# A gated recurrence on Trainium2: the state's low part from a scan, the kept part as (z-1)*h on VectorE

## The chip, the cores and the metric

The kernel runs on the 8 cores of one Trainium2 chip. The 128 sequences are split, 16 to a core, and the cores never speak to each other. The metric is the time on the device in microseconds of the slowest core. All times below are microseconds unless ns is written.

## The reference

A gated recurrent layer of width 256 runs over 64 steps of a sequence; its states are added to its input. `video` is a condition that is the same for all steps, x has the shape (128, 64, 256), and all is float32.

```python
vz = video @ C_z + b_z            # vr, vh likewise
xz = einsum('btd,de->bte', seq, W_z)   # xr, xh likewise
def step(h, xs):
    z = sigmoid(xzt + h @ U_z + vz)
    r = sigmoid(xrt + h @ U_r + vr)
    hh = tanh(xht + r * h @ U + vh)
    h_new = (1.0 - z) * h + z * hh
    return (h_new, h_new)
x = x + transposed states of scan(step, h0 = 0)
```

## The kernel before

Each core keeps features on the 128 partitions. A value of one step is 128 x 32: two halves of the 256 features (NC = 2) times 16 sequences (B). All sums before a gate are gathered in six banks of PSUM (`pre`, one for each gate R, Z, H and for each parity of a chunk of 16 steps). ScalarE seeds a bank with the constant part v, TensorE adds the projections of x for the whole chunk as fillers between steps (`project`, `PRODUCTS`, `FILLERS`: 36 products over 15 steps), and each step adds its products with the state.

Precision is kept by splitting. Every U is split in two f16 parts, `u_hi` and `u_lo`; the state, multiplied by 4096 (`STATE`), into `h_hi` and `h_lo`, and r*h into `rh_hi` and `rh_lo`. A product with U is then high*high, low*high and high*low. The W products of x are split alike in a 32-bit format (`x_hi`, `x_lo`).

The high parts are made from guesses, so that their products can start before the exact gate is known. `hh_guess` is the tanh of sums with the high part of r*h alone, and gives `h_hi`; `r_guess` is the r gate from `h_hi` alone, and gives `rh_hi` of the next step. The exact values then come in as `rh_lo` and `h_lo`, the difference between the exact value and the high part that was used; any high part is right as long as the low part belongs to it.

The order on each engine is the order in which the code is written; semaphores join the engines. An instruction carries one wait; a second one becomes an instruction of its own ahead of it, which waits for the semaphore named last in the code. For step t:

- ScalarE (lines 519 to 562): r (L524, into PSUM), keep = sigmoid(-sum) = 1 - z (L528), z (L529), hh_guess (L533), hh (L544, into PSUM), then what is due of the longer copies (seed L474, x_hi L466), r_guess (L558). Every fourth step two copies of 128x128 (`seed_guess`, L488) open the sums of the guesses.
- VectorE (lines 645 to 695; nearly all instructions have the line of `combine`, L629): rh = r*h, rh_lo = rh - rh_hi, s = keep*h, q_guess = z*hh_guess, h_hi = s + q_guess, hi_less_s = h_hi - s, q = z*hh, h_lo = q - hi_less_s, h_all = s + q (the new state), rh_hi = r_guess*h_hi; every fourth step the result of four steps (y_sb, L642), and on four steps of a chunk a piece of x_lo (L687). In a profile `frames` is the tile that holds rh_hi, h_hi and h_lo, with zeros beside them.
- TensorE (lines 426 to 456): on rh_hi the guess sums of H (L332), then its products with u_hi and u_lo (L324), one filler (L354), on rh_lo its products (L316), the other fillers; on h_hi the guess sums of R, R with u_hi and u_lo, Z with u_hi, then on h_lo the R products (L316), Z with u_lo, Z with h_lo (L324). The last 15 steps have a product of zeros as a filler (L365).

## Time and profile before

| | us |
|---|---|
| median of 3 runs | 149.92 |
| lowest and highest run | 149.33, 150.26 |
| the profiled execution's own time | 149.62 |
| its span, first to last instruction, slowest core | 147.8 |
| spans of the 8 cores | 145.5 to 147.8 |

The profile is one execution, seen on its slowest core (core 3). The span leaves out what lies before the first and behind the last instruction, here 1.8. In a timeline each row is one instruction, or several alike; its length runs from its start to its end, and starts on VectorE and ScalarE may overlap the end of the row before. "idle before" names who ended a wait.

### The profile page before, as it was taken

The page shows a single profiled execution, that of the slowest core. Times are in us where ns is not written, and L with a number is a line of the kernel's source. Part 1 is how long each engine was busy: PE and PEld are TensorE (multiplying, and loading weights), DVE is VectorE, ACT ScalarE, POOL GpSimd, SP SyncE. Part 2 cuts the span into 40 slices and gives each one's busy share as a digit, 9 for nine tenths or more (in the row PEclk, how much of TensorE's full clock was granted, in tenths as well). Part 3 has the DMA queues.
Part 4 walks back from the last instruction along what each step waited for, and adds up shares of the span by engine and source line. Part 5 has one row for each costly group of instructions (what it writes and reads, how often), then busy time and mean ns, then how long its engine had stood idle before and what let it go on. Part 6 is the DMA issues. An engine that isn't in the chain of part 4 may idle for free.

```text
span 147.8 us, 7218 instructions; the slowest of 8 cores (145.5 to 147.8 us)
## 1 busy us (share of the span) xinstructions
PE 137.5 (93%) x2967; PEld 111.5 (75%) x2967; DVE 112.6 (76%) x680; ACT 76.1 (51%) x430; POOL 3.5 (2%) x7
## 2 busy tenths in 40 slices
PE   7579999999999999999999999999999899998982
PEld 2268998878888878788888788888887667776661
DVE  0543738888787888888788888887887878787873
ACT  3034346655555576555546566554545454545451
POOL 1007000000000000000000000000000000000000
PEclk9965599999999999999999999999999999999999
DMA  4998000000000020000000100000000100000100
GB/s 120 220 279 297 11 0 4 9 4 0 4 4 0 7 75 0 4 7 0 7 4 0 71 9 0 7 4 7 0 4 4 73 4 4 0 4 0 62 4 18
DMA packets 2913, 4.94 MB, mean 33 GB/s; under 512 B 704, under 2 KB 832, under 8 KB 2880
## 3 DMA queue, kind: packets, MB, share of 16 engines
q1 hardware_dynamic: 2880, 4.48, 9.8%
q8 instruction: 23, 0.38, 1.1%
q14 instruction: 10, 0.08, 0.2%
HBM read 3.43 MB, written 1.05 MB: 30 GB/s over the span
## 4 chain that ended last, share of the span: by engine, by line
PE 80%; DVE 7%; DMA 4%; ACT 3%; issue 2%; SPq 1%; DVEq 0%
PE pre L324 25%; PE pre L354 18%; PE pre L316 17%; PE r_ps L332 9%; PE hh_ps L332 5%; DMA c_raw<-c 4%; PE pre L365 3%; DVE rh L629 2%; DVE rh_lo L629 2%; PE hh_ps L373 2%; ACT r_ps L524 2%; DVE frames L629 1%; PE r_ps L373 1%; SPq L280 1%; ACT x_hi L466 0%
## 5 line engine op out<-in xcount | busy, mean ns | idle before, releaser
L324 PE MATMUL pre<-frames,u_hi 128*128 128x48 f16 x1008 | 60.3, 183 | 0.0
L324 PE MATMUL pre<-frames,u_lo 128*128 128x48 f16 x756 | 48.7, 183 | 0.0
L324 PEld LDWEIGHTS pre<-frames,u_hi 128*128 128x128 f16 x1008 | 43.2, 96 | 0.0
L324 PEld LDWEIGHTS pre<-frames,u_lo 128*128 128x128 f16 x756 | 32.4, 96 | 0.0
L544 ACT ACTIVATE hh_ps<-pre 128x32 f32<-128x32 f32 x64 | 11.7, 182 | 23.1 <-PE pre L316 21.2
L558 ACT ACTIVATE r_guess<-r_ps 128x32 f32<-128x32 f32 x62 | 12.2, 198 | 15.2 <-PE r_ps L332 15.2
L524 ACT ACTIVATE r_ps<-pre 128x32 f32<-128x32 f32 x63 | 11.5, 182 | 15.8 <-PE pre L316 14.4
L316 PE MATMUL pre<-rh_lo,u_hi 128*128 128x16 f16 x252 | 16.3, 173 | 3.1 <-DVE rh_lo L629 2.8
L316 PEld LDWEIGHTS pre<-rh_lo,u_hi 128*128 128x128 f16 x252 | 10.4, 96 | 10.9 <-DVE rh_lo L629 8.8
L332 PEld LDWEIGHTS r_ps<-frames,u_hi 128*128 128x128 f16 x248 | 10.5, 96 | 10.5 <-DVE frames L629 4.1
L629 DVE SCALAR_TENSOR_TENSOR rh<-r_ps,h_all 128x32 f32<-128x32 f32 x63 | 12.0, 191 | 7.5 <-ACT r_ps L524 6.5
L332 PE MATMUL r_ps<-frames,u_hi 128*128 128x48 f16 x248 | 16.6, 185 | 1.1 <-DVE frames L629 0.5
L332 PE MATMUL hh_ps<-frames,u_hi 128*128 128x48 f16 x248 | 16.9, 186 | 0.2 <-DVE frames L629 0.2
L316 PE MATMUL pre<-frames,u_hi 128*128 128x16 f16 x252 | 16.2, 173 | 0.0
L629 DVE SCALAR_TENSOR_TENSOR frames<-r_guess,frames 128x32 f16<-128x32 f32 x62 | 11.9, 192 | 4.2 <-ACT r_guess L558 1.2
L354 PE MATMUL pre<-x_lo,w_hi 128*128 128x256 f32 x48 | 14.8, 353 | 0.0
L354 PE MATMUL pre<-x_hi,w_lo 128*128 128x256 f32 x48 | 14.0, 347 | 0.0
L354 PE MATMUL pre<-x_hi,w_hi 128*128 128x256 f32 x48 | 13.8, 355 | 0.0
L629 DVE SCALAR_TENSOR_TENSOR rh_lo<-rh,frames 128x32 f16<-128x32 f32 x63 | 12.1, 192 | 2.2
L629 DVE SCALAR_TENSOR_TENSOR frames<-q,hi_less_s 128x32 f16<-128x32 f32 x62 | 11.9, 192 | 2.1
L629 DVE SCALAR_TENSOR_TENSOR frames<-s,q_guess 128x32 f16<-128x32 f32 x62 | 11.9, 192 | 2.1
L528 ACT ACTIVATE keep<-pre 128x32 f32<-128x32 f32 x63 | 12.4, 197 | 2.2
(60 smaller groups left out, 201.3 us busy)
## 6 DMA issues: line engine op xcount, KB each, us to landing
x_sb<-x_t SPq DMA_DIRECT2D x4, 256.0 KB, 8.5
u_raw<-u SPq DMA_DIRECT2D x3, 256.0 KB, 3.7
c_raw<-c SPq DMA_DIRECT2D x3, 256.0 KB, 6.2
w_raw<-w SPq DMA_DIRECT2D x3, 256.0 KB, 7.7
...
```

The source lines that it names most:

```text
L280: sp.dma_start(u_raw[:, g], u_all[g]).then_inc(u_loaded[g], 16)
L316: mm = nc.tensor.matmul(sums(t, g)[:, m], weights[:, g, k, m * P:(m + 1) * P], moving[:, k], start=False, stop=last and k == NC - 1, skip_ ...
L324: mm = nc.tensor.matmul(out_wide, weights[:, g, k, m * P:(m + 1) * P], framed[name][:, k, part], start=False, stop=False, skip_group_check ...
L332: mm = nc.tensor.matmul(out_wide, u_hi[:, g, k, m * P:(m + 1) * P], framed[name][:, k, part], start=False, stop=False, skip_group_check=True)
L354: mm = nc.tensor.matmul(chunk_sums(c, g, m), weights[:, g, k, m * P:(m + 1) * P], chunk_of(moving, c)[:, :, k], start=False, stop=False, s ...
L365: return nc.tensor.matmul(bank[:], zero.to_broadcast([P, P]), zero.to_broadcast([P, 512]), start=True, stop=True)
L373: mm = nc.tensor.matmul(v_ps[g][:, m], c_raw[:, g, k, m * P:(m + 1) * P], cond_t[:, k], start=(g != H and m + k == 0), stop=(k == NC - 1), ...
L524: nc.scalar.activation(r, sums(t, R), ACT.Sigmoid, scale=back_r).then_inc(r_ready, 1)
L528: nc.scalar.activation(keep[:], sums(t, Z), ACT.Sigmoid, scale=minus_back_z).then_inc(gates_ready, 1)
L544: nc.scalar.activation(hh, sums(t, H), ACT.Tanh, scale=back_h).then_inc(hh_ready, 1)
L558: nc.scalar.activation(r_guess[:].rearrange("p m b -> p (m b)"), guess_sums(t + 1, R), ACT.Sigmoid, scale=back_r).then_inc(r_guess_ready, 1)
L629: return nc.vector.scalar_tensor_tensor(out=place, in0=a, scalar=scale, in1=b, op0=ALU.mult, op1=op)
```

## The change

The last steps of the low part become one instruction. ScalarE writes z*4096 (`z_state`) to the odd places of a tile `factors`, whose even places stay zero, and hh to the even places of `terms`; VectorE writes s_less_hi = s - h_hi to the odd places. A scan along the 64 places, state = factor*state + term, gives hh at an even place and z_state*hh + s - h_hi, which is h_lo, at the odd place behind it. It goes in f16 to a tile `row`, and TensorE reads h_lo there with a stride of two elements. keep is gone: VectorE makes minus_s = (z-1)*h, and its negative stands for s. q and the new state are made behind the scan, the state behind rh_hi.

On VectorE the instructions of a step stand in this order before and after (step with a piece of x_lo). `frames` is rh_hi or h_hi (before also h_lo), `terms` as an output is s_less_hi, `row` is the output of the scan.

Before:

```order
L629 SCALAR_TENSOR_TENSOR rh<-r_ps,h_all 128x32
L629 SCALAR_TENSOR_TENSOR rh_lo<-rh,frames 128x32
L629 SCALAR_TENSOR_TENSOR s<-keep,h_all 128x32
L629 SCALAR_TENSOR_TENSOR q_guess<-z,hh_guess 128x32
L629 SCALAR_TENSOR_TENSOR frames<-s,q_guess 128x2x16
L629 SCALAR_TENSOR_TENSOR hi_less_s<-frames,s 128x32
L629 SCALAR_TENSOR_TENSOR q<-z,hh_ps 128x32
L629 SCALAR_TENSOR_TENSOR frames<-q,hi_less_s 128x2x16
L629 SCALAR_TENSOR_TENSOR h_all<-s,q 128x32
L629 SCALAR_TENSOR_TENSOR frames<-r_guess,frames 128x2x16
```

After:

```order
L690 SCALAR_TENSOR_TENSOR rh<-h_all,r_ps 128x32
L700 SCALAR_TENSOR_TENSOR minus_s<-z,h_all 128x32
L690 SCALAR_TENSOR_TENSOR rh_lo<-rh,frames 128x32
L690 SCALAR_TENSOR_TENSOR q_guess<-z,hh_guess 128x32
L718 TENSOR_TENSOR x_lo<-x_sb,x_hi 128x32
L690 SCALAR_TENSOR_TENSOR frames<-q_guess,minus_s 128x2x16
L690 SCALAR_TENSOR_TENSOR terms<-minus_s,frames 128x32
L760 SCALAR_TENSOR_TENSOR row<-factors,terms 128x64
L690 SCALAR_TENSOR_TENSOR q<-factors,terms 128x32
L690 SCALAR_TENSOR_TENSOR frames<-r_guess,frames 128x2x16
L690 SCALAR_TENSOR_TENSOR h_all<-q,minus_s 128x32
L710 SCALAR_TENSOR_TENSOR y_sb<-h_all,x_sb 128x32
```

s has become minus_s and moved ahead of rh_lo; q and h_lo have become the scan, with q behind it; the new state has moved behind rh_hi; an x_lo or y piece lies behind q_guess and a y piece at the end.

On ScalarE a step before is this (`hh_ps` is hh):

```order
L524 ACTIVATE r_ps<-pre 128x32
L528 ACTIVATE keep<-pre 128x32
L529 ACTIVATE z<-pre 128x32
L533 ACTIVATE hh_guess<-hh_ps 128x32
L544 ACTIVATE hh_ps<-pre 128x32
L558 ACTIVATE r_guess<-r_ps 128x32
```

After, with the start of the next step (`terms` is hh, `factors` is z_state):

```order
L582 ACTIVATE r_ps<-pre 128x32
L585 ACTIVATE z<-pre 128x32
L591 ACTIVATE hh_guess<-hh_ps 128x32
L594 ACTIVATE factors<-z 128x32
L605 ACTIVATE terms<-pre 128x32
L612 ACTIVATE r_guess<-r_ps 128x32
L521 CAST x_hi<-x_sb 128x256
L582 ACTIVATE r_ps<-pre 128x32
```

keep has gone, z_state is new and stands ahead of hh, and the half copy of x_hi stands behind r_guess, where whole copies stood ahead of it.

On TensorE, from the guess sums of R on, before:

```order
L332 MATMUL r_ps<-frames,u_hi 128x48 x4
L324 MATMUL pre<-frames,u_hi 128x48 x4
L324 MATMUL pre<-frames,u_lo 128x48 x4
L324 MATMUL pre<-frames,u_hi 128x48 x4
L316 MATMUL pre<-frames,u_hi 128x16 x4
L324 MATMUL pre<-frames,u_lo 128x48 x4
L324 MATMUL pre<-frames,u_hi 128x48 x4
```

After (`row` is h_lo):

```order
L386 MATMUL r_ps<-frames,u_hi 128x48 x4
L363 MATMUL pre<-frames,u_hi 128x48 x4
L363 MATMUL pre<-frames,u_lo 128x48 x4
L363 MATMUL pre<-frames,u_hi 128x48 x4
L363 MATMUL pre<-frames,u_lo 128x48 x4
L355 MATMUL pre<-row,u_hi 128x16 x4
L376 MATMUL pre<-row,u_hi 128x48 x3
L376 MATMUL pre<-row,u_hi 128x16
```

Z with u_lo has moved ahead of the products with h_lo, so that one group of four matmuls is left between the last R product and the end of Z's sum.

Other parts of the change: the three seeds of chunk 1 are made ahead of the loop, x_hi of chunk 1 ahead of hh of step 0, its four x_lo pieces ahead of the first state; later seeds and x_hi copies come in halves; x_lo comes in pieces of one or two steps and y one step at a time, in some steps in two halves. The table X_LO_PIECES and the sets BLOCK_STEPS (2, 12, 22, ...) and HALVED_BEFORE place them so that ten steps have 128 VectorE instructions, waits counted, and every 128th of them falls right behind the new state of a step in BLOCK_STEPS, which has no y piece there. On VectorE the waits that are instructions of their own are now for VectorE's own results, those for another engine are carried by the instruction. GpSimd fills `row` and `factors` with zeros at the start. Code left out of the diff makes the counts of the semaphores follow.

```diff
--- before.py
+++ after.py
...
         z = sb("z", [P, NC, B])
-        keep = sb("keep", [P, NC, B])
+        factors = sb("factors", [P, NC, B, 2])
+        terms = sb("terms", [P, NC, B, 2])
+        z_state, hh, s_less_hi = factors[:, :, :, 1], terms[:, :, :, 0], terms[:, :, :, 1]
         r_guess, hh_guess = sb("r_guess", [P, NC, B]), sb("hh_guess", [P, NC, B])
...
-        s, q, q_guess = sb("s", [P, NC, B]), sb("q", [P, NC, B]), sb("q_guess", [P, NC, B])
-        hi_less_s = sb("hi_less_s", [P, NC, B])
+        minus_s = sb("minus_s", [P, NC, B])
+        q, q_guess = sb("q", [P, NC, B]), sb("q_guess", [P, NC, B])
...
-        FRAMED = ("rh_hi", "h_hi", "h_lo")
+        FRAMED = ("rh_hi", "h_hi")
...
-        rh_hi, h_hi, h_lo = (framed[name][:, :, EDGE:EDGE + B] for name in FRAMED)
+        rh_hi, h_hi = (framed[name][:, :, EDGE:EDGE + B] for name in FRAMED)
+        row = sb("row", [P, EDGE + NC * B + EDGE, 2], F16)
+        scanned = row[:, EDGE:EDGE + NC * B]
+        h_lo_row = row[:, :, 1]
+        h_lo = h_lo_row[:, EDGE:EDGE + NC * B].rearrange("p (k b) -> p k b", k=NC)
...
         SEEDING = (Z, H, R)
-        SEED_STEPS = {0: H, 1: R, 3: Z}
-        X_HI_STEP = 13
-        X_LO_STEPS = (1, 2, 4, 5)
+        SEED_STEPS = {-1: (H, 0), 0: (H, 1), 1: (R, 0), 3: (R, 1), 4: (Z, 0), 5: (Z, 1)}
+        HALF = CHUNK // 2
+        X_HI_STEPS = {4: (2, 0), 5: (2, HALF), CHUNK + 8: (3, 0), CHUNK + 9: (3, HALF)}
+        BLOCK_STEPS = range(2, T, 10)
+        X_LO_PIECES = {}
+        x_steps = iter(range(2 * CHUNK, T))
+        for t in (*range(6, 12), *range(14, 22), 24, 25, *range(26, 32), *range(34, 42)):
+            start = next(x_steps)
+            X_LO_PIECES[t] = (start, 2 if t in (26, 27) else 1)
+            if t in (26, 27):
+                next(x_steps)
+        HALVED_BEFORE = {2, 4, 5, *range(44, 52), *range(54, 62)}
...
         PRODUCTS = [(g, m, part, k) for g, part in
-                    ((H, HI_HI), (R, HI_HI), (H, LO_HI), (R, LO_HI), (R, HI_LO), (H, HI_LO),
-                     (Z, HI_HI), (Z, LO_HI), (Z, HI_LO))
+                    ((H, HI_HI), (H, LO_HI), (R, HI_HI), (R, LO_HI), (Z, HI_HI), (Z, LO_HI),
+                     (R, HI_LO), (H, HI_LO), (Z, HI_LO))
                     for m in range(NC) for k in range(NC)]
...
                                               start=False, stop=False, skip_group_check=True)
                 return mm
+            def times_u_h_lo(t, g):
+                bank = pre[t // CHUNK % 2][g][:].rearrange("p t m b -> p (t m b)")
+                for k in range(NC):
+                    for m in range(NC):
+                        at = (t % CHUNK * NC + m) * B
+                        before = EDGE if k == 0 and at >= EDGE else 0
+                        behind = EDGE if k == NC - 1 and m == 0 and at + B + EDGE <= 512 else 0
+                        start = EDGE + k * B
+                        mm = nc.tensor.matmul(bank[:, at - before:at + B + behind],
+                                              u_hi[:, g, k, m * P:(m + 1) * P],
+                                              h_lo_row[:, start - before:start + B + behind],
+                                              start=False, stop=False, skip_group_check=True)
+                return mm
...
-                project(todo, products[:1])
+                project(todo, products[:2])
                 pe.wait_ge(rh_lo_ready, t)
                 times_u(t, H, u_hi, rh_lo, last=True).then_inc(hh_summed, 1)
-                project(todo, products[1:])
+                project(todo, products[2:])
...
                 times_u_framed(t + 1, R, u_lo, "h_hi")
                 times_u_framed(t + 1, Z, u_hi, "h_hi")
+                times_u_framed(t + 1, Z, u_lo, "h_hi")
                 pe.wait_ge(h_lo_ready, t + 1)
                 times_u(t + 1, R, u_hi, h_lo, last=True).then_inc(r_summed, 1)
-                times_u_framed(t + 1, Z, u_lo, "h_hi")
-                times_u_framed(t + 1, Z, u_hi, "h_lo").then_inc(z_summed, 1)
+                times_u_h_lo(t + 1, Z).then_inc(z_summed, 1)
...
+            act.wait_ge(guess_marked, 1)
+            for g in (H, R, Z):
+                seed(1, g)
...
                     nc.scalar.activation(r, sums(t, R), ACT.Sigmoid, scale=back_r).then_inc(r_ready, 1)
                 act.wait_ge(z_summed, t + 1)
-                if t:
-                    nc.scalar.activation(keep[:], sums(t, Z), ACT.Sigmoid, scale=minus_back_z).then_inc(gates_ready, 1)
                 nc.scalar.activation(z[:], sums(t, Z), ACT.Sigmoid, scale=back_z).then_inc(gates_ready, 1)
+                if t == 0:
+                    take_x_hi(1)
                 if 0 < t < T - 1:
                     act.wait_ge(hh_guess_summed, t)
                     nc.scalar.activation(hh_guess[:].rearrange("p m b -> p (m b)"), guess_sums(t, H), ACT.Tanh, scale=back_h).then_inc(gates_ready, 1)
+                    act.wait_ge(gates_ready, z_count(t))
+                    nc.scalar.activation(z_state, z[:], ACT.Copy, scale=STATE).then_inc(z_state_ready, 1)
...
                 nc.scalar.activation(hh, sums(t, H), ACT.Tanh, scale=back_h).then_inc(hh_ready, 1)
                 if t == 0:
...
                     seed_guess(0, H)
-                    take_x_hi(1)
-                if at == X_HI_STEP and c + 2 < CHUNKS:
-                    take_x_hi(c + 2)
-                if at in SEED_STEPS and c + 1 < CHUNKS:
-                    seed(c + 1, SEED_STEPS[at])
...
                 if t % GROUP == GROUP - 2 and t + GROUP < T:
-                    act.wait_ge(h_made, q_count(t))
                     seed_guess(t // GROUP + 1, H)
+                if t in X_HI_STEPS:
+                    take_x_hi(*X_HI_STEPS[t], HALF)
+                if at in SEED_STEPS and 0 < c < CHUNKS - 1:
+                    g, half = SEED_STEPS[at]
+                    seed(c + 1, g, half * HALF, HALF)
+                if at == CHUNK - 1 and c + 2 < CHUNKS:
+                    g, half = SEED_STEPS[-1]
+                    seed(c + 2, g, half * HALF, HALF)
         @block.vector
         def _(dve):
...
-            def rh_low(t):
+            def rh_low_and_minus_s(t):
+                h_old = h_all[:, t - 1]
                 dve.wait_ge(r_ready, t)
-                combine(rh[:], r, h_all[:, t - 1], ALU.mult).then_inc(rh_made, 1)
+                if t == 1 or t - 1 in BLOCK_STEPS:
+                    dve.wait_ge(h_made, h_count(t - 1))
+                combine(rh[:], h_old, r, ALU.mult).then_inc(rh_made, 1)
+                dve.wait_ge(gates_ready, z_count(t))
+                nc.vector.scalar_tensor_tensor(out=minus_s[:], in0=z[:], scalar=1.0, in1=h_old, op0=ALU.subtract,
+                                               op1=ALU.mult).then_inc(s_made, 1)
                 dve.wait_ge(rh_made, rh_count(t))
                 combine(rh_lo[:], rh[:], rh_hi[:], ALU.subtract).then_inc(rh_lo_ready, 1)
...
-            for t in range(T - 1):
...
-                rh_low(t)
-                dve.wait_ge(gates_ready, keep_count(t))
-                combine(s[:], keep[:], h_old, ALU.mult).then_inc(s_made, 1)
+            def output(steps, halves=slice(0, NC)):
+                return result(y_sb[:, steps, halves], h_all[:, steps, halves], x_sb[:, steps, halves])
+            def low_of_x(start, n):
+                part = slice(start, start + n)
+                nc.vector.tensor_tensor(x_lo[:, part], x_sb[:, part], x_hi[:, part].bitcast(F32),
+                                        ALU.subtract).then_inc(x_lo_ready[start // CHUNK], 1)
+            dve.wait_ge(x_hi_ready, part_count(1))
+            for start in range(CHUNK, 2 * CHUNK, GROUP):
+                low_of_x(start, GROUP)
...
+            pending = 0
+            for t in range(1, T - 1):
+                rh_low_and_minus_s(t)
                 dve.wait_ge(gates_ready, hh_guess_count(t))
                 z_times(q_guess[:], hh_guess[:]).then_inc(s_made, 1)
+                if t == 1:
+                    output(slice(0, 1)).then_inc(y_ready, 1)
+                    pending = 1
+                if t in HALVED_BEFORE:
+                    output(slice(pending, t), slice(1, NC)).then_inc(y_ready, 1)
+                    pending = t
+                if t in X_LO_PIECES:
+                    if X_LO_PIECES[t][0] % CHUNK == 0:
+                        dve.wait_ge(x_hi_ready, part_count(X_LO_PIECES[t][0] // CHUNK))
+                    low_of_x(*X_LO_PIECES[t])
                 dve.wait_ge(s_made, q_guess_count(t))
-                combine(h_hi[:], s[:], q_guess[:], ALU.add).then_inc(h_made, 1)
+                combine(h_hi[:], q_guess[:], minus_s[:], ALU.subtract).then_inc(h_made, 1)
                 dve.wait_ge(h_made, h_hi_count(t))
-                combine(hi_less_s[:], h_hi[:], s[:], ALU.subtract).then_inc(h_made, 1)
+                combine(s_less_hi, minus_s[:], h_hi[:], ALU.subtract, scale=-1.0).then_inc(h_made, 1)
                 dve.wait_ge(hh_ready, t + 1)
-                z_times(q[:], hh).then_inc(h_made, 1)
-                dve.wait_ge(h_made, q_count(t))
-                combine(h_lo[:], q[:], hi_less_s[:], ALU.subtract).then_inc(h_lo_ready, 1)
-                combine(h_new, s[:], q[:], ALU.add).then_inc(h_made, 1)
-                dve.wait_ge(h_made, h_count(t))
+                dve.wait_ge(h_made, s_less_hi_count(t))
+                nc.vector.tensor_tensor_scan(scanned.rearrange("p kb two -> p (kb two)"),
+                                             factors[:].rearrange("p k b two -> p (k b two)"),
+                                             terms[:].rearrange("p k b two -> p (k b two)"),
+                                             0.0, ALU.mult, ALU.add).then_inc(h_lo_ready, 1)
+                combine(q[:], z_state, hh, ALU.mult).then_inc(h_made, 1)
                 dve.wait_ge(r_guess_ready, t)
                 combine(rh_hi[:], r_guess[:], h_hi[:], ALU.mult).then_inc(rh_made, 1)
...
+                dve.wait_ge(h_made, q_count(t))
+                combine(h_all[:, t], q[:], minus_s[:], ALU.subtract).then_inc(h_made, 1)
+                if t not in BLOCK_STEPS:
+                    dve.wait_ge(h_made, h_count(t))
+                    if t + 1 in HALVED_BEFORE:
+                        output(slice(pending, t + 1), slice(0, 1))
+                    else:
+                        output(slice(pending, t + 1)).then_inc(y_ready, 1)
+                        pending = t + 1
             t = T - 1
-            rh_low(t)
-            dve.wait_ge(gates_ready, z_count(t))
-            combine(s[:], keep[:], h_all[:, t - 1], ALU.mult).then_inc(s_made, 1)
+            rh_low_and_minus_s(t)
+            output(slice(pending, t)).then_inc(y_ready, 1)
...
```

## Rows read from the trace of the kernel before

**Rows 1.** The page: engine shares and, in 40 slices, the granted TensorE clock.

```profile
PE 137.5 (93%) x2967; PEld 111.5 (75%) x2967; DVE 112.6 (76%) x680; ACT 76.1 (51%) x430; POOL 3.5 (2%) x7
...
PEclk9965599999999999999999999999999999999999
```

**Rows 2.** Timeline of step 24: start, length, engine, line, operation, tiles, [idle before <-releaser].

```profile
67.53 0.18 ACT L524 ACTIVATE r_ps<-pre 128x32 f32<-128x32 f32 x1 [0.34 <-PE pre L316]
...
67.75 0.20 ACT L528 ACTIVATE keep<-pre 128x32 f32<-128x32 f32 x1
67.75 0.19 DVE L629 SCALAR_TENSOR_TENSOR rh<-r_ps,h_all 128x32 f32<-128x32 f32 x1
...
67.84 0.19 ACT L529 ACTIVATE z<-pre 128x32 f32<-128x32 f32 x1
...
67.92 0.20 ACT L533 ACTIVATE hh_guess<-hh_ps 128x32 f32<-128x32 f32 x1
67.97 0.19 DVE L629 SCALAR_TENSOR_TENSOR rh_lo<-rh,frames 128x32 f16<-128x32 f32 x1
...
68.18 0.18 DVE L629 SCALAR_TENSOR_TENSOR q_guess<-z,hh_guess 128x32 f32<-128x32 f32 x1
...
68.40 0.19 DVE L629 SCALAR_TENSOR_TENSOR frames<-s,q_guess 128x32 f16<-128x32 f32 x1
68.52 0.18 ACT L544 ACTIVATE hh_ps<-pre 128x32 f32<-128x32 f32 x1 [0.39 <-PE pre L316]
68.63 0.19 DVE L629 SCALAR_TENSOR_TENSOR hi_less_s<-frames,s 128x32 f32<-128x32 f16 x1
...
68.74 0.18 DVE L629 SCALAR_TENSOR_TENSOR q<-z,hh_ps 128x32 f32<-128x32 f32 x1
...
68.95 0.19 DVE L629 SCALAR_TENSOR_TENSOR frames<-q,hi_less_s 128x32 f16<-128x32 f32 x1
...
68.97 0.20 ACT L558 ACTIVATE r_guess<-r_ps 128x32 f32<-128x32 f32 x1 [0.27 <-PE r_ps L332]
...
69.20 0.26 PE L316 MATMUL pre<-frames,u_hi 128*128 128x16 f16 x4
69.28 0.19 DVE L629 SCALAR_TENSOR_TENSOR frames<-r_guess,frames 128x32 f16<-128x32 f32 x1
...
69.31 0.26 PE L324 MATMUL pre<-frames,u_lo 128*128 128x48 f16 x4
...
69.50 0.18 ACT L524 ACTIVATE r_ps<-pre 128x32 f32<-128x32 f32 x1 [0.33 <-PE pre L316]
```

**Rows 3.** Timeline, ScalarE: the r gates of steps 2 and 63, 61 intervals apart.

```profile
24.05 0.18 ACT L524 ACTIVATE r_ps<-pre 128x32 f32<-128x32 f32 x1 [0.24 <-PE pre L316]
...
144.38 0.18 ACT L524 ACTIVATE r_ps<-pre 128x32 f32<-128x32 f32 x1 [0.27 <-PE pre L316]
```

**Rows 4.** Timeline across steps 16 and 17, where a seed stands ahead of r_guess.

```profile
52.76 0.59 ACT L474 COPY pre<-v 128x512 f32<-128x512 f32 x1
...
53.27 0.20 ACT L558 ACTIVATE r_guess<-r_ps 128x32 f32<-128x32 f32 x1
...
53.58 0.19 DVE L629 SCALAR_TENSOR_TENSOR frames<-r_guess,frames 128x32 f16<-128x32 f32 x1 [0.17 <-ACT r_guess L558]
53.65 0.18 ACT L524 ACTIVATE r_ps<-pre 128x32 f32<-128x32 f32 x1 [0.18 <-PE pre L316]
...
55.69 0.18 ACT L524 ACTIVATE r_ps<-pre 128x32 f32<-128x32 f32 x1 [0.24 <-PE pre L316]
```

**Rows 5.** Timeline, ScalarE: z and hh of step 0.

```profile
17.99 0.20 ACT L529 ACTIVATE z<-pre 128x32 f32<-128x32 f32 x1 [1.93 <-PE pre L354]
19.87 0.18 ACT L544 ACTIVATE hh_ps<-pre 128x32 f32<-128x32 f32 x1 [1.68 <-PE pre L354]
```

**Rows 6.** Groups of VectorE instructions by form: longer operations, count | busy us, mean ns.

```profile
L687 DVE TENSOR_TENSOR x_lo<-x_sb,x_hi 128x128 fp32r<-128x128 f32 x12 | 3.4, 284 | 0.0
...
L600 DVE TENSOR_TENSOR v_plain<-hh_ps,small_sb 128x64 f32<-128x64 f32 x1 | 0.2, 225 | 2.8 <-PE hh_ps L373 2.8
```

More of the change, by code:

```diff
@@ new lines, in _ @@
+            dve.wait_ge(gates_ready, z_count(0))
+            dve.wait_ge(hh_ready, 1)
+            z_times(h_hi[:], hh).then_inc(h_made, 1)
+            z_times(h_all[:, 0], hh).then_inc(h_made, 1)
+            dve.wait_ge(h_made, h_count(0))
+            combine(h_lo, h_all[:, 0], h_hi[:], ALU.subtract).then_inc(h_lo_ready, 1)
+            low_of_u(H)
+            dve.wait_ge(r_ready, 1)
+            combine(rh_hi[:], h_all[:, 0], r, ALU.mult).then_inc(rh_made, 1)
+            pending = 0
+            for t in range(1, T - 1):
+                rh_low_and_minus_s(t)
```

99 lines of the change are left out of this document (42 added, 57 removed).

## The prediction

> **What bounds the kernel now.** I read the page first, for engine shares and the granted clock. TensorE is busy 93% of the span, yet that does not make it the limit, because its matmuls are pipelined and their ends are modelled; its granted clock is at the full level (2.4 GHz) in every slice from the sixth on, so the clock is no term of the sum [rows 1]. VectorE is busy 76%, ScalarE 51% [rows 1]. Shares do not say what one step waits for, so next I read the timeline of one step of the recurrence, from one r gate to the next [rows 2]. Writing each start as a distance from the r gate's start at 67.53:
>
> r 0, rh 0.22, keep 0.22, z 0.31, hh_guess 0.39, rh_lo 0.44, q_guess 0.65, high part of the state (h_hi) 0.87, hh 0.99, hi_less_s 1.10, q 1.21, low part (h_lo) 1.42, the h_lo matmuls 1.67, rh_hi 1.75, next r 1.97.
>
> The reader is to see two chains that meet. One goes through TensorE: r, rh, rh_lo, matmuls, hh, and hh's end at 1.17 frees q 0.04 later. The other stays on VectorE: rh, rh_lo, s, q_guess, h_hi, hi_less_s, q; a dependent instruction starts 0.22 after the one before, an independent one 0.11 after (hi_less_s to q). Both reach q at 1.21. After it every step pays q to h_lo (0.21), h_lo (0.19), and 0.36 from its end to the next r.
>
> The first and last r rows stand 120.33 apart (24.05 to 144.38) with 61 intervals between them [rows 3]. Fifty-four are 1.96 or 1.97; seven are 2.02 to 2.04. Taking 1.965 as the common step, the seven carry 120.33 - 119.87 = 0.46 in all. One of them: a 0.59 copy (the seed of a bank) stands ahead of r_guess on ScalarE, r_guess comes at 53.27 and rh_hi at 53.58, so rh_hi is only 0.07 ahead of the r at 53.65 where it is 0.22 ahead in the step above; the guess chain that hangs on it is late, and the r after it comes at 55.69, 2.04 later [rows 4].
>
> **The change, part by part.** The profiled execution took 149.62 with a span of 147.8; the median of the runs is 149.92, 0.30 above. I sum against 149.62.
>
> Startup to r of step 1: three seeds of 0.59 move ahead of the loop, the x_hi copy moves ahead of hh of step 0, and four x_lo pieces (128x128, 0.284 each) ahead of h_hi of step 0. z of step 0 starts at 17.99 and hh at 19.87, both when TensorE lets them [rows 5]; before, ScalarE was idle 1.93 ahead of z, which covers the three seeds (1.8) nearly, then the x_hi copy, of as many elements as a seed, fits before 19.87 and the x_lo pieces end near 20.1. I take 0. If the cover fails it costs up to 0.6.
>
> Step 1 starts cold, with its guess chain late; it gets the new scan path without the freed gaps: +0.05.
>
> The step. The order of VectorE becomes rh, minus_s, rh_lo, q_guess, h_hi, s_less_hi (written into terms), a bare wait for that own result, scan, q, rh_hi, h_all. Step by step from r:
> - rh 0.21. minus_s needs z. keep is gone and z's low-weight matmuls now stand ahead of the h_lo wait, so z's sum ends one group of four matmuls after r's (such groups start 0.11 apart: 69.20 and 69.31 [rows 2]) and z starts near 0.11, ends 0.30, minus_s 0.33. rh 0.21 + 0.11 would be 0.32 anyway.
> - rh_lo 0.44, unchanged: it was bound by rh + 0.22 and is now behind minus_s + 0.11. So hh stays at 0.985; it now writes SBUF, and tanh and sigmoid rows that do so take 0.20 instead of 0.18 [rows 2]: hh is usable at 0.985 + 0.20 + 0.03 = 1.22.
> - q_guess 0.555 instead of 0.65, since s no longer stands ahead of it. It needs hh_guess, which follows rh_hi by 0.55 and ScalarE's queue; with rh_hi at 1.61 (below) that is 0.22 + 0.23 = 0.45, so VectorE's own order decides. The x_lo or y piece behind q_guess lies in the 0.22 that h_hi waits for.
> - h_hi 0.77, s_less_hi 1.00, ending 1.19.
> - The scan waits for two things. In before, rh_hi has a bare wait too: r_guess ends at 53.47 and rh_hi starts 0.11 later, where an attached wait costs 0.03 [rows 4, 2]. I charge the same 0.11 for the own result: 1.19 + 0.11 = 1.30. The other path gives 1.22, so the scan starts at 1.30. Behind it in VectorE's queue wait q, rh_hi and h_all, and TensorE waits for its output; ScalarE's new wait, of z_state for z, holds back only hh, and z_state can run at 0.33, long before 0.985.
> - The scan itself is in no row. It has 64 elements. From below, a 128x64 VectorE operation takes 0.225; from above, the 128x128 one takes 0.284 [rows 6]. Every element needs the finished multiply and add of its neighbour, two operations in a row, so 64 elements are nearest to 128 independent ones. With the 0.01 that an f16 output costs here (h_lo 0.19, q 0.18 [rows 2]) I take 0.29.
> - The end is 1.59, and + 0.353 gives the next r at 1.943; I use 1.94. It was 1.612 + 0.353 = 1.965.
>
> A rule speaks against the change here: the Trainium skill, DVE: opcode table, instruction layouts, handler registers and perf-mode slots, section 6 (Datapath and trigger behaviour), says that the built-in scan sends its result back to an earlier stage and runs at half throughput. By that rule an estimate for 64 elements is also 0.29, and by full throughput 0.225; no run here shows it yet.
>
> Covers: q follows the scan by 0.21 (1.51), rh_hi 0.11 later (1.61), before 1.75, and needs r_guess, which follows h_hi by 0.555 and ends at 1.53; h_all at 1.73, y at 1.95, rh of the next step at 2.15. TensorE gets its guess matmuls at 1.01, five groups last until 1.52, h_lo arrives at 1.64. So none is the bound, but at a step of 1.86 the slack of q_guess is all that is left. h_all moves behind rh_hi and nobody waits for it but rh and y. Where every 128th instruction lies I price at 0: no interval of before that I cannot explain otherwise is long [rows 3, 4]. The many small y, x_lo and half seeds lie in gaps; as nothing long now stands ahead of r_guess, the 0.46 goes.
>
> Sum: 61 x (1.965 - 1.94) = 1.53, + 0.46 - 0.05 = 1.94 saved; 149.62 - 1.94 = 147.7 on the scale of the profiled execution, 148.0 on the median's. I say 147.8, between them.
>
> **The rivals.**
> A scan at one element per cycle. Against: the chained operations. For: every VectorE row here has a slope near 1 ns per element (0.225 to 0.284 for 64 more) [rows 6]. Scan 0.225, step 1.875: 61 x 0.09 = 5.5, + 0.4, time 143.7.
> The bare wait is free for an own result. For: it may be passed while the engine still works; against: the 0.11 of rh_hi. Then the scan starts at 1.22, the step is 1.86: 6.4 + 0.4, time 142.8.
> The scan is slower than my upper row (the slower side). At three cycles per element, or with a fixed part of its own of 0.07, it takes 0.36: step 2.01, 61 x 0.045 = 2.7 lost, 0.4 back, time 151.9. It decides from 0.32 on, where 61 steps lose 0.4; that is only 0.03 above what I take. For: the chained add; against: nothing else in the rows.
> The change does not do what it says for z: z still comes 0.21 after r, as keep does now [rows 2]. Then minus_s is at 0.43, rh_lo at 0.54 and both chains are 0.09 late: 61 x 0.07 lost, less 0.4, time 153.5. Against: one group of matmuls is 0.11, and no wait is left between.
>
> **How the numbers follow.** My forecast 0.50, the fast scan 0.13, the free wait 0.17, the slow scan 0.14, z late 0.06. The forecast's own range is 0.02 per step either way, 146.5 to 149.0. The range must reach the two fast rivals, 142.8, and half of the slow side, 150.8. A measurement of this kernel tells about 1% from no change, so faster is below 148.4: most of the forecast's own range (0.33), both fast rivals (0.30): 0.63. Same: 0.15 of the forecast, 0.05 of the slow ones: 0.20. Slower: 0.02 and 0.15: 0.17.
>
> **What would show it.** In the changed profile: r to r 1.94 throughout with no interval of 2.03; minus_s 0.33 and rh_lo 0.44 after r; q_guess 0.56, h_hi 0.77; scan start 0.11 after the end of s_less_hi; scan duration 0.29; z 0.11 after r. The prediction is wrong if the scan row reads 0.23 or over 0.32, if the scan starts at 1.22, if z comes 0.2 after r, if the start of step 1 moves by more than 0.3, or if the guess matmuls rather than VectorE's order set q_guess.

## The result

| | before | after |
|---|---|---|
| median of the runs, us | 150.07 (4 runs) | 147.75 (4 runs, 147.36 to 148.74) |
| profiled execution, its span | 149.62, 147.8 | 147.87, 146.1 |
| r of step 1 / 2 / 63 | 21.72 / 24.05 / 144.38 | 22.32 / 24.70 / 142.61 |
| mean of the 61 steps between | 1.9726 | 1.933 |

The ratio is 0.986, with a 95% interval of 0.981 to 0.991; 147.8 was forecast. All ratios compare executions in the chip's fast state alone. The page of after, the rows that answer to [rows 1], with its scan (62 of them, mean 291 ns) and the chain that ended last:

```profile
PE 131.2 (90%) x2967; PEld 109.3 (75%) x2967; DVE 117.9 (81%) x761; ACT 78.3 (54%) x437; POOL 3.6 (2%) x9
...
PEclk9975589999999999999999999999999999999999
...
PE 52%; DVE 31%; ACT 5%; DMA 5%; issue 4%; SPq 1%; DVEq 0%
...
L760 DVE TENSOR_TENSOR_SCAN row<-factors,terms 128x64 f16<-128x64 f32 x62 | 18.1, 291 | 6.4
```

VectorE is busier than before, and its share of the chain that ended last went from 7% to 31%. That it does more and the kernel is faster is no contradiction: only what stands between one r and the next counts. Step 24 of after, VectorE and ScalarE, the answer to [rows 2]:

```profile
67.22 0.18 ACT L582 ACTIVATE r_ps<-pre 128x32 f32<-128x32 f32 x1 [0.41 <-PE pre L355]
67.32 0.20 ACT L585 ACTIVATE z<-pre 128x32 f32<-128x32 f32 x1
...
67.43 0.19 DVE L690 SCALAR_TENSOR_TENSOR rh<-h_all,r_ps 128x32 f32<-128x32 f32 x1
67.55 0.19 DVE L700 SCALAR_TENSOR_TENSOR minus_s<-z,h_all 128x32 f32<-128x32 f32 x1
67.66 0.19 DVE L690 SCALAR_TENSOR_TENSOR rh_lo<-rh,frames 128x32 f16<-128x32 f32 x1
67.77 0.18 DVE L690 SCALAR_TENSOR_TENSOR q_guess<-z,hh_guess 128x32 f32<-128x32 f32 x1
...
67.99 0.19 DVE L690 SCALAR_TENSOR_TENSOR frames<-q_guess,minus_s 128x32 f16<-128x32 f32 x1
68.20 0.20 ACT L605 ACTIVATE terms<-pre 128x32 f32<-128x32 f32 x1 [0.42 <-PE pre L355]
68.21 0.19 DVE L690 SCALAR_TENSOR_TENSOR terms<-minus_s,frames 128x32 f32<-128x32 f32 x1
68.51 0.29 DVE L760 TENSOR_TENSOR_SCAN row<-factors,terms 128x64 f16<-128x64 f32 x1
68.72 0.17 DVE L690 SCALAR_TENSOR_TENSOR q<-factors,terms 128x32 f32<-128x32 f32 x1
68.80 0.18 DVE L690 SCALAR_TENSOR_TENSOR frames<-r_guess,frames 128x32 f16<-128x32 f32 x1
...
69.15 0.18 ACT L582 ACTIVATE r_ps<-pre 128x32 f32<-128x32 f32 x1
```

The `terms` row of ScalarE is hh, that of VectorE s_less_hi. From r: z 0.10, minus_s 0.33, rh_lo 0.44, q_guess 0.55, h_hi 0.77, hh 0.98, s_less_hi 0.99 (ends 1.18), scan 1.29, next r 1.93. The reader is to see the hole of 0.11 between s_less_hi's end (68.40) and the scan's start (68.51), although both results that the scan waits for are there at 68.40. The r gates of steps 2 and 63, which answer to [rows 3]:

```profile
24.70 0.18 ACT L582 ACTIVATE r_ps<-pre 128x32 f32<-128x32 f32 x1 [0.34 <-PE pre L355]
...
142.61 0.18 ACT L582 ACTIVATE r_ps<-pre 128x32 f32<-128x32 f32 x1 [0.33 <-PE pre L355]
```

They are 117.91 apart where before had 120.33, and no interval between them is above 1.94: the loop gave back 2.42. Against it, the profiled execution reached r of step 1 0.60 later, and step 1 itself took 2.38 where it had taken 2.33. TensorE's first products with the loaded c_raw explain the 0.60 on these two cores, before and after:

```profile
8.82 3.56 PE hh_ps L373 x16
```

```profile
9.47 3.57 PE hh_ps L427 x16
```

They start 0.65 later, and from there r of step 1 is 12.90 away before and 12.85 after. Over the eight cores that r stands at 19.51 to 21.72 before (20.75 in the mean) and at 19.77 to 22.32 after (21.04), and the distance behind the first products with c_raw is 11.45 to 12.99 and 11.59 to 12.99. I take the difference as the loads' scatter and not as a price of the change; a price of up to some 0.3 can't be told from it.

### The profile page after: what moved, and what is told of

Its sections match the earlier page's. It is cut to its first block, busy times and chain, and to the rows that moved or that the text cites. A ratio compares the mean times of both kernels' runs of the same rounds, so it can differ in the third digit from the quotient of the medians.

```text
span 146.1 us, 7311 instructions; the slowest of 8 cores (143.5 to 146.1 us)
## 1 busy us (share of the span) xinstructions
PE 131.2 (90%) x2967; PEld 109.3 (75%) x2967; DVE 117.9 (81%) x761; ACT 78.3 (54%) x437; POOL 3.6 (2%) x9
## 4 chain that ended last, share of the span: by engine, by line
PE 52%; DVE 31%; ACT 5%; DMA 5%; issue 4%; SPq 1%; DVEq 0%
PE pre L363 16%; PE pre L355 11%; PE pre L408 9%; PE r_ps L386 7%; DVE rh L690 6%; DVE frames L690 5%; ACT r_ps L582 5%; DMA c_raw<-c 5%; DVE minus_s L700 4%; DVE rh_lo L690 4%; DVE q_guess L690 3%; PE pre L419 3%; PE hh_ps L427 2%; DVE y_sb L710 2%; DVE row L760 2%
## 5 line engine op out<-in xcount | busy, mean ns | idle before, releaser
L363 PE MATMUL pre<-frames,u_hi 128*128 128x48 f16 x756 | 45.2, 183 | 0.0
L605 ACT ACTIVATE terms<-pre 128x32 f32<-128x32 f32 x64 | 12.9, 202 | 24.8 <-PE pre L355 23.6
L760 DVE TENSOR_TENSOR_SCAN row<-factors,terms 128x64 f16<-128x64 f32 x62 | 18.1, 291 | 6.4
L355 PE MATMUL pre<-row,u_hi 128*128 128x16 f16 x252 | 16.3, 173 | 0.0
L710 DVE SCALAR_TENSOR_TENSOR y_sb<-h_all,x_sb 128x32 f32<-128x32 f32 (+2 forms) x76 | 14.0, 185 | 1.9
L376 PE MATMUL pre<-row,u_hi 128*128 128x48 f16 (+1 forms) x252 | 15.4, 179 | 0.0
L594 ACT ACTIVATE factors<-z 128x32 f32<-128x32 f32 x62 | 14.2, 229 | 0.0
L690 DVE SCALAR_TENSOR_TENSOR terms<-minus_s,frames 128x32 f32<-128x32 f32 x62 | 12.0, 194 | 2.1
L585 ACT ACTIVATE z<-pre 128x32 f32<-128x32 f32 x64 | 12.7, 198 | 0.4 <-PE pre L408 0.2
L419 PE MATMUL pre<-const-float32-0.0 128*128 128x512 f16 x29 | 12.0, 500 | 0.8 <-PEq L816 0.8
```

Of the source, the lines that this page charges most:

```text
L355: mm = nc.tensor.matmul(sums(t, g)[:, m], weights[:, g, k, m * P:(m + 1) * P], moving[:, k], start=False, stop=last and k == NC - 1, skip_ ...
L363: mm = nc.tensor.matmul(out_wide, weights[:, g, k, m * P:(m + 1) * P], framed[name][:, k, part], start=False, stop=False, skip_group_check ...
L376: mm = nc.tensor.matmul(bank[:, at - before:at + B + behind], u_hi[:, g, k, m * P:(m + 1) * P], h_lo_row[:, start - before:start + B + beh ...
L419: return nc.tensor.matmul(bank[:], zero.to_broadcast([P, P]), zero.to_broadcast([P, 512]), start=True, stop=True)
L594: nc.scalar.activation(z_state, z[:], ACT.Copy, scale=STATE).then_inc(z_state_ready, 1)
L605: nc.scalar.activation(hh, sums(t, H), ACT.Tanh, scale=back_h).then_inc(hh_ready, 1)
```

## The experiments

All start from the changed kernel. The theory that they test is that of the prediction: the scan takes two operations' time per element, the bare wait in front of it (a wait that is an instruction of its own) costs 0.11, and both stand on the path. "Step" is the distance from r to r in the trace, and step 3 is that from r of step 3 to r of step 4.

**The scan undone.** q comes first again and h_lo is q + s_less_hi; all else stays.

```diff
-                dve.wait_ge(h_made, s_less_hi_count(t))
-                nc.vector.tensor_tensor_scan(scanned.rearrange("p kb two -> p (kb two)"),
...
-                                             0.0, ALU.mult, ALU.add).then_inc(h_lo_ready, 1)
                 combine(q[:], z_state, hh, ALU.mult).then_inc(h_made, 1)
+                dve.wait_ge(h_made, q_count(t))
+                combine(h_lo, q[:], s_less_hi, ALU.add).then_inc(h_lo_ready, 1)
```

> The scan is undone, all else is as changed: q = z_state*hh, then h_lo = q + s_less_hi. Theory (the step is the sum of VectorE's own order, and the scan saves 0.03 of it): q starts when hh is there, 1.21 after r, h_lo at 1.43, next r at 1.97; 61 steps of 1.965 against 1.933, time about 149.7 (2.0 over the changed kernel). Rival (the gain is in the moved seeds, x_hi and y pieces and in TensorE's new order, not in the scan): the step stays at 1.94 or below, time within 0.5 of the changed kernel.

Measured: 150.73 (the median of 6 runs), ratio to before 1.0075 (1.0031 to 1.0119): slower than both kernels. The common step is 1.99. Step 24:

```profile
67.40 0.18 ACT L582 ACTIVATE r_ps<-pre 128x32 f32<-128x32 f32 x1 [0.47 <-PE pre L355]
...
68.38 0.20 ACT L605 ACTIVATE terms<-pre 128x32 f32<-128x32 f32 x1 [0.42 <-PE pre L355]
...
68.61 0.19 DVE L690 SCALAR_TENSOR_TENSOR q<-factors,terms 128x32 f32<-128x32 f32 x1
...
68.84 0.20 DVE L690 SCALAR_TENSOR_TENSOR row<-q,terms 128x32 f16<-128x32 f32 x1
```

The scan is worth 0.06 a step (1.933 against 1.991), not 0.03; the rest of the change costs 0.025 a step against the common 1.965 of before, which I had as nothing. q starts at 1.21 behind r, as in [rows 2], but h_lo starts 0.23 after q (0.21 there) and takes 199 ns (0.19 there).

**Its tiles undone too.** hh, s_less_hi, z_state and h_lo lie in tiles of their own without gaps; hh stays in SBUF.

```diff
-        z_state, hh, s_less_hi = factors[:, :, :, 1], terms[:, :, :, 0], terms[:, :, :, 1]
+        z_state = sb("z_state", [P, NC, B])[:]
+        s_less_hi = sb("s_less_hi", [P, NC, B])[:]
+        hh = sb("hh", [P, NC, B])[:]
...
-        row = sb("row", [P, EDGE + NC * B + EDGE, 2], F16)
+        row = sb("row", [P, EDGE + NC * B + EDGE], F16)
```

> The version without the scan (e1_no_scan), whose step was 1.99, with hh, s_less_hi and z_state each in a tile of its own and h_lo in a row without gaps, so that nothing on the chain reads or writes every second element. Theory (0.01 each on q and h_lo comes from the interleaved tiles, the other 0.02 from tanh's result in SBUF instead of PSUM): q 0.186, h_lo 0.192, step 1.975, 149.6 us. Rival (the layout costs nothing and all of it is order or SBUF): step 1.99 as in e1_no_scan, 150.5.

Measured: step 1.98 (151.77, one run; its slowest core began the loop late, r of step 1 at 23.20, so the step is compared and not the time). h_lo is back at 192 ns from 199, q stays at 193 where [rows 2] had 0.18 with hh in PSUM. So of the 0.025 about 0.01 is the interleaved layout, and about 0.015 stays. Most of that is q's longer row. tanh into SBUF takes 198 ns where it took 0.18 in [rows 2], but q still starts at 1.21, so this hardly reaches the step. That hh's place in SBUF is what makes q longer is argued and not shown: no run put hh back into PSUM. h_lo goes with the theory, q with the rival, and the step between them.

**An ordinary operation in the scan's place.** The same operands and sizes, min instead of multiply and add; the low part of the state is then not what the reference needs.

```diff
-                nc.vector.tensor_tensor_scan(scanned.rearrange("p kb two -> p (kb two)"),
+                nc.vector.tensor_tensor(scanned.rearrange("p kb two -> p (kb two)"),
...
-                                             0.0, ALU.mult, ALU.add).then_inc(h_lo_ready, 1)
+                                             ALU.min).then_inc(h_lo_ready, 1)
```

> A plain two-operand operation (minimum) over the same 64 places stands where the scan was, so the low part of the state is wrong values; it shows what the scan's own length is worth. Theory: it takes 0.225 instead of 0.291, starts at 1.29 as the scan does, and the step falls by the same 0.066 to 1.867; time about 143.7. Rival (rh_hi or the guess chain stands close behind): the step falls by less than 0.05, with q_guess later than 0.55 after r.

Measured: 143.73, mean step 1.874.

```profile
66.68 0.23 DVE L760 TENSOR_TENSOR row<-factors,terms 128x64 f16<-128x64 f32 x1
```

It starts at 1.29 behind r (65.39) like the scan and takes 0.06 less, and the step falls by 0.06: the scan's length is on the path in full.

**Scans of four sizes**, each followed by an ordinary instruction of the same size, behind the kernel's last result.

```diff
+            for n in (32, 64, 128, 256):
...
+                nc.vector.tensor_tensor_scan(sized[n][:], flat[:, 512:512 + n], flat[:, 0:n], 0.0,
+                                             ALU.mult, ALU.min).then_inc(probed, 1)
+                dve.wait_ge(probed, done + 1)
+                combine(plain[n][:], flat[:, 0:n], flat[:, 512:512 + n], ALU.min).then_inc(probed, 1)
```

> The changed kernel, and after its last result four scans (multiply, then minimum) of 32, 64, 128 and 256 elements per partition with f16 results, each followed by an ordinary two-operand VectorE instruction of the same size, each waiting for the one before. Theory (a scan pays two cycles of 1.04 ns for each element, and the same fixed part of about 0.16 as an ordinary one): 0.22, 0.29, 0.42 and 0.69 us; ordinary ones 0.19, 0.22, 0.29 and 0.42. Rival (one cycle for each element and a fixed part that is 0.07 larger): 0.26, 0.29, 0.36 and 0.49. The time of the whole grows by some 3.5 us and says nothing.

```profile
144.37 0.22 DVE L796 TENSOR_TENSOR_SCAN sized<-x_sb 128x32 f16<-128x32 f32 x1
144.62 0.19 DVE L690 SCALAR_TENSOR_TENSOR plain<-x_sb 128x32 f16<-128x32 f32 x1
144.85 0.29 DVE L796 TENSOR_TENSOR_SCAN sized<-x_sb 128x64 f16<-128x64 f32 x1
145.17 0.23 DVE L690 SCALAR_TENSOR_TENSOR plain<-x_sb 128x64 f16<-128x64 f32 x1
145.43 0.43 DVE L796 TENSOR_TENSOR_SCAN sized<-x_sb 128x128 f16<-128x128 f32 x1
145.89 0.29 DVE L690 SCALAR_TENSOR_TENSOR plain<-x_sb 128x128 f16<-128x128 f32 x1
146.22 0.69 DVE L796 TENSOR_TENSOR_SCAN sized<-x_sb 128x256 f16<-128x256 f32 x1
146.94 0.42 DVE L690 SCALAR_TENSOR_TENSOR plain<-x_sb 128x256 f16<-128x256 f32 x1
```

From 64 to 256 elements the scan grows by 0.40 and the ordinary one by 0.19: 2.1 and 1.0 ns an element, with the same fixed part of 0.16. By the rule of the Trainium skill, DVE: opcode table, instruction layouts, handler registers and perf-mode slots, section 6 (Datapath and trigger behaviour), the built-in scan runs at half throughput; the trace agrees, 2.1 against 1.0 ns.

**The other wait bare.** The scan's two waits change places.

```diff
-                dve.wait_ge(hh_ready, t + 1)
                 dve.wait_ge(h_made, s_less_hi_count(t))
+                dve.wait_ge(hh_ready, t + 1)
```

> The changed kernel with the scan's two waits exchanged: the one for hh stands bare, the one for VectorE's own s_less_hi is carried by the scan. Theory (any bare wait lets the instruction behind it start 0.11 after the event, a carried one 0.03): hh ends at 1.18 to 1.19, scan still at 1.29, step 1.93, 147.8. Rival (only the wait for an own result is dear): own result ends at 1.19, scan at 1.22, step 1.87, 144.

```profile
68.17 0.19 DVE L690 SCALAR_TENSOR_TENSOR terms<-minus_s,frames 128x32 f32<-128x32 f32 x1
68.47 0.29 DVE L760 TENSOR_TENSOR_SCAN row<-factors,terms 128x64 f16<-128x64 f32 x1
```

The scan still starts 0.30 after s_less_hi, 1.29 after r at 67.18; step 1.93, 147.59. hh and s_less_hi end together here (1.19 and 1.18), so either wait can be the last one. What costs 0.11 is that a wait is bare, whether it is for VectorE's own result or for ScalarE's.

**One semaphore for both.** s_less_hi and hh count up hh_ready, and the scan carries one wait for the sum 2t + 1 (the counts of h_made shrink by one a step).

```diff
-                combine(s_less_hi, minus_s[:], h_hi[:], ALU.subtract, scale=-1.0).then_inc(h_made, 1)
-                dve.wait_ge(hh_ready, t + 1)
-                dve.wait_ge(h_made, s_less_hi_count(t))
+                combine(s_less_hi, minus_s[:], h_hi[:], ALU.subtract, scale=-1.0).then_inc(hh_ready, 1)
+                dve.wait_ge(hh_ready, terms_count(t))
```

> hh (ScalarE) and s_less_hi (VectorE) count up one semaphore, so that the scan carries its only wait and no wait instruction stands ahead of it. Theory (a wait that is an instruction of its own costs 0.11 behind the releaser, a carried one 0.03): the scan starts at 1.21 to 1.22 after r instead of 1.29, the step is 1.855 to 1.865, time 143.2 to 143.8. Rival (the own result is simply late and the wait's form is free): the scan stays at 1.29, time unchanged within 0.5. Second rival (two engines counting one semaphore costs something): the scan starts between, 1.24 to 1.28.

Measured: 144.01 (5 runs), ratio to before 0.961 (0.958 to 0.963), better than both kernels. Step 24, and the page's chain:

```profile
DVE 60%; PE 25%; issue 5%; DMA 4%; ACT 3%; SPq 1%
...
65.75 0.18 ACT L582 ACTIVATE r_ps<-pre 128x32 f32<-128x32 f32 x1 [0.34 <-PE pre L355]
...
66.75 0.19 DVE L690 SCALAR_TENSOR_TENSOR terms<-minus_s,frames 128x32 f32<-128x32 f32 x1
66.98 0.29 DVE L759 TENSOR_TENSOR_SCAN row<-factors,terms 128x64 f16<-128x64 f32 x1
...
67.62 0.18 ACT L582 ACTIVATE r_ps<-pre 128x32 f32<-128x32 f32 x1
```

The scan follows s_less_hi by 0.23, as the other dependent instructions of the step follow theirs (0.22), and the next r is at 1.87. The wait that the scan still carries costs 0.04, so the bare one cost 0.07 more than a carried one.

**z later.** The state's high-part products of z stand behind those of h_lo for r again.

```diff
-                times_u_framed(t + 1, Z, u_lo, "h_hi")
                 pe.wait_ge(h_lo_ready, t + 1)
                 times_u(t + 1, R, u_hi, h_lo, last=True).then_inc(r_summed, 1)
+                times_u_framed(t + 1, Z, u_lo, "h_hi")
```

> Z's products with the low weights go back behind R's products with h_lo, where they were before the change. Theory: z starts 0.21 after r instead of 0.10, minus_s 0.43, rh_lo 0.54, and both chains are 0.10 late: step 2.03, time about 153.8. Rival (rh_lo's delay is partly absorbed because hh has 0.07 to spare before the scan): the scan's start moves by VectorE's order alone, again 0.10, but hh may move without price; the step would then still be 2.03, so a step under 1.98 would speak against both and for z not being on the path.

Measured: 153.3; z starts 0.20 after r, minus_s 0.43, rh_lo 0.53, the scan 1.38, and the step is 2.025. One group of matmuls ahead of z costs 0.09 a step, so the new order of TensorE is a condition of the gain.

**Whole seeds ahead of r_guess**, six of 128x512 again.

```diff
+                if 0 < c < CHUNKS - 1 and at in (0, 1, 3):
+                    seed(c + 1, {0: H, 1: R, 3: Z}[at])
                 if 0 < t < T - 1:
                     act.wait_ge(r_guess_summed, t)
```

> The changed kernel with the seeds of chunks 1 and 2 whole again (128x512, 0.59 each) and ahead of r_guess, in six steps, as before the change. Theory: the delay still exists, but q_guess now has 0.1 of slack, so an affected step loses only what goes beyond it: r_guess is about 0.15 late, rh_hi at 1.75 instead of 1.58, and the steps read 1.95 to 1.97; together +0.1 to +0.2, 147.9. Rival (the seeds were worth the whole 0.46 that I credited to moving them): six or seven steps of 1.99 to 2.01, 148.2 or more.

Steps 17, 18, 20, 33, 34 and 36 read 2.07, 2.03, 2.07, 2.08, 2.02 and 2.07: 0.76 above 1.93 in all, and 0.75 to 0.79 on every core. My theory (0.1 to 0.2) is wrong; the rival (0.46 or more) is right on the sum, though each step is longer than the 1.99 to 2.01 that it named. From step 16, whose r stands at 50.98, into 17:

```profile
52.05 0.60 ACT L529 COPY pre<-v 128x512 f32<-128x512 f32 x1
52.57 0.20 ACT L614 ACTIVATE r_guess<-r_ps 128x32 f32<-128x32 f32 x1
52.91 0.18 ACT L582 ACTIVATE r_ps<-pre 128x32 f32<-128x32 f32 x1
...
53.36 0.20 ACT L591 ACTIVATE hh_guess<-hh_ps 128x32 f32<-128x32 f32 x1
```

```profile
52.80 0.19 DVE L686 SCALAR_TENSOR_TENSOR frames<-r_guess,frames 128x32 f16<-128x32 f32 x1 [0.15 <-ACT r_guess L614]
52.91 0.19 DVE L686 SCALAR_TENSOR_TENSOR h_all<-q,minus_s 128x32 f32<-128x32 f32 x1
53.13 0.19 DVE L706 SCALAR_TENSOR_TENSOR y_sb<-h_all,x_sb 128x32 f32<-128x32 f32 x1
53.24 0.18 DVE L686 SCALAR_TENSOR_TENSOR rh<-h_all,r_ps 128x32 f32<-128x32 f32 x1
...
53.59 0.19 DVE L686 SCALAR_TENSOR_TENSOR q_guess<-z,hh_guess 128x32 f32<-128x32 f32 x1
```

And q_guess of the same step in before, where r stands at 53.65 [rows 4]:

```profile
54.36 0.19 DVE L629 SCALAR_TENSOR_TENSOR q_guess<-z,hh_guess 128x32 f32<-128x32 f32 x1
```

Here `frames` is rh_hi. The seed holds r_guess until 1.59 behind r, where step 24 of after has 1.33: it is 0.26 late and not the 0.15 of my theory, and rh_hi is 0.24 late (1.82 against 1.58). In step 17 hh_guess therefore ends at 53.56 and q_guess starts at 0.68 behind r, 0.13 later than the 0.55 of after; the step is 0.14 longer. In before the same seed moved q_guess only from 0.65 to 0.71. The seed holds q_guess at about the same place in both kernels; what has changed is that q_guess undisturbed now stands 0.10 earlier.

A second delay, which my theory did not have, runs beside the first. The changed order has h_all behind rh_hi, so the delay also reaches h_all, the result y behind it, and rh, which is at 0.33 instead of 0.21. By VectorE's own order q_guess would then start at about 0.65. In step 17 hh_guess comes 0.03 behind that and decides; in steps 18 and 34, which were not long in before (1.96), the two meet within 0.01 or 0.02 and q_guess starts at 0.64. That each delay alone would cost about 0.1 is read from these rows; no run separates them. The whole time (147.88, r of step 1 at 21.55) hides the loss: with the start of after it would be 0.8 more.

**Every 128th instruction.** The three kernels without the bare wait in front of the scan (scan undone, its tiles undone too, one semaphore) each have a long step 3, on all eight cores: 2.13 to 2.16, 2.14 to 2.15, 2.10 to 2.13, where their other steps are 1.99, 1.98 and 1.87. In the one-semaphore kernel:

```profile
26.22 0.18 ACT L582 ACTIVATE r_ps<-pre 128x32 f32<-128x32 f32 x1
26.32 0.20 ACT L585 ACTIVATE z<-pre 128x32 f32<-128x32 f32 x1
26.54 0.20 ACT L591 ACTIVATE hh_guess<-hh_ps 128x32 f32<-128x32 f32 x1
```

```profile
26.43 0.19 DVE L690 SCALAR_TENSOR_TENSOR rh<-h_all,r_ps 128x32 f32<-128x32 f32 x1 [0.18 <-ACT r_ps L582]
26.81 0.19 DVE L700 SCALAR_TENSOR_TENSOR minus_s<-z,h_all 128x32 f32<-128x32 f32 x1 [0.19 <-ACT hh_guess L591]
```

z is in time, ending at 26.52, yet minus_s stands 0.38 behind rh instead of 0.11. The row names hh_guess and not z as what ended the wait, and hh_guess ends at 26.74, 0.07 ahead of minus_s. In the kernel with the scan undone, whose r of step 3 stands at 25.41, hh_guess comes 0.10 earlier in the step and so does minus_s, again 0.07 behind its end:

```profile
25.63 0.20 ACT L591 ACTIVATE hh_guess<-hh_ps 128x32 f32<-128x32 f32 x1
```

```profile
25.90 0.19 DVE L700 SCALAR_TENSOR_TENSOR minus_s<-z,h_all 128x32 f32<-128x32 f32 x1
```

On all eight cores of all three runs the distance is 0.06 to 0.08. z and hh_guess count up the same semaphore, and minus_s needs only z's count; yet it went when hh_guess had counted. That explains the two sizes of the delay, but not why z's count was not enough. In all three programs minus_s of step 3 is VectorE's instruction 60, counted from 0, one of the places (60, 188, 316 and on) that the change keeps behind the new state. Four runs moved what stands there, by memsets of a spare tile at VectorE's start:

```diff
             nc.vector.memset(least[:], 2.0**(U_TOP - U_BITS_MAX) / P).then_inc(ones_ready, 1)
+            for j in range(2):
+                nc.vector.memset(spare[:, j:j + 1], 0.0)
```

Two in the one-semaphore kernel:

> This kernel is the one-semaphore version (VectorE's s_less_hi and ScalarE's hh count up the same semaphore, so that the scan has one wait) with two memsets of a spare column added at the start of VectorE. They move the 128-instruction boundaries two places back in the program: the first now meets the bare wait behind the new state of step 2 instead of minus_s of step 3. Theory (boundary): step 3 goes from 2.12 to 1.87, nothing else moves, 143.8 us and a step mean of 1.873. Rival (the long step 3 has another cause, such as a late z or a disturbed start): step 3 stays at 2.1, 144.0.

Ten in the changed kernel:

> The changed kernel with ten memsets of spare columns added at the start of VectorE, while it waits for loads. All six 128-instruction boundaries then meet rh_lo (step 2) or minus_s (steps 12, 22, 32 and so on) in the middle of the chain instead of the instruction behind the new state. Theory (a crossing costs 0.16 to 0.26 wherever it falls in the chain, as in step 3 of the two runs before): six steps of 2.1 to 2.2, together +1.0 to +1.5, 148.8 to 149.3 us. Rival 1 (my forecast's price of nothing): all steps 1.93, 147.8. Rival 2 (only the first crossing after the start costs something, later ones are fetched ahead): one long step near step 2, +0.2, 148.0.

Eleven in the changed kernel:

> The changed kernel with eleven memsets of spare columns at the start of VectorE (the last such run had ten): instruction 60 of its program, which is minus_s of step 3 in the two runs with a long step 3, is now minus_s of step 2, and the later places at every 128th (188, 316 and on) are rh. Theory: the first block of instructions ends there and the delay of 0.16 to 0.27 shows only when it falls between rh and minus_s, once: step 2 reads 2.05 to 2.15, all others 1.93, 148.0 us. Rival: position 60 is not what matters (it belonged to the place and time of step 3 in those two programs), and every step reads 1.93, 147.7.

Twelve in the one-semaphore kernel:

> The one-semaphore version with twelve such memsets: instruction 60 is minus_s of step 2 there. Theory: step 2 reads 2.1 and step 3 1.86, 144.1 us. Rival (as above): steps 2 and 3 read 1.89 and 1.86, 143.8. If step 3 still reads 2.1, the place in the recurrence and not the instruction's number makes it long.

None of the four has a long step from step 2 on, on any core. (One core of the run with two memsets has a step 1 of 2.61 where the other seven have 2.34 or 2.35; there z waits for TensorE, and minus_s follows z as usual.) Two memsets, which put the bare wait behind the new state at place 60, took step 3 from 2.10 to 2.13 down to 1.86 or 1.87 (143.96 over 6 runs, ratio 0.961, 0.958 to 0.964: the 0.25 is under what the times tell). But with ten (146.94), eleven (147.20) and twelve (143.64), instruction 60 was rh_lo or minus_s of step 2, and in the two of the changed kernel the later places were minus_s (ten) or rh (eleven) of six steps more, and nothing was late. So an instruction's number alone does not make it late, and step 3 alone does not either; the two together did, three times out of three. The cause stays open. What is shown is its price, one delay of 0.14 to 0.26 in a run, and that minus_s goes 0.07 behind the end of hh_guess. (One core of the one-semaphore kernel also had a step 53 of 1.97, with hh_guess 0.42 behind r; I did not follow it up.)

## Why the prediction was right, and where it was off

- **The step**: 1.94 forecast, 1.933 measured. minus_s, rh_lo, q_guess, h_hi and s_less_hi stand within 0.01 of the forecast; the scan starts at 1.29 (1.30) and takes 291 ns (0.29). That a bare wait costs 0.11 and that the scan pays twice per element are each shown by a run of its own (the other wait bare and one semaphore; four sizes and the ordinary operation).
- **Which chain decides**: both chains met in after within 0.01 (hh and s_less_hi at 0.98 and 0.99), and VectorE's bare wait sets the scan's start, as forecast.
- **What the scan replaces**: here the prediction had no term, and the first experiment's expectation was off. The prediction adds up the new path directly, so its 1.94 does not need to know what the same kernel costs without the scan. The expectation put that at 1.97 and it was 1.99. The scan's path is worth 0.058 a step, and 0.026 of it only pays for the longer q and the interleaved tiles; what is left is the 0.032 between 1.965 and 1.933.
- **The long intervals**: 0.46 forecast to go, and they went. 61 x (1.965 - 1.933) is 1.95, and with 0.46 it is the measured 2.42 within 0.01. Putting whole seeds back cost 0.76, more than before, since q_guess undisturbed now stands earlier.
- **Startup**: 0 forecast, and more than 0.3 named as a sign of being wrong. In the profiled execution it was 0.60, and the mean over the eight cores 0.29. The sign did appear; the 0.65 of c_raw accounts for it on the core shown, where ScalarE was also still idle for 0.24 ahead of z of step 0, so that the moved seeds had not made it late. Step 1 is 2.38 where it was 2.33, the 0.05 that was forecast.
- **How close the number is**: closer than its terms. In the profiled executions the loop gave back 2.42 where 1.99 was summed, the start took 0.60 where 0 was, and 1.75 was saved where 1.94 was forecast. That these two differences nearly cancel is luck.
- **Every 128th instruction**: priced at 0. In the changed kernel nothing is late, so the sum holds. As a general price it missed: three neighbours of the kernel each paid 0.14 to 0.26 once.
- **The rivals.** A fast scan is out by the 291 ns, a slow one too, a free bare wait by the 0.11, and z came 0.10 after r, not 0.21. The free wait's time was nevertheless reached, by one semaphore: a scan at 1.22 to 1.23 was forecast to give a step of 1.86, and gave 1.87 in the mean (1.86 to 1.90, without step 3 and the 1.97 of step 53).
